# Attention scores of two heads on the two 64-row halves of TensorE's array

## The chip, the cores and the metric

One NeuronCore of a Trainium2 chip runs the whole program in one launch. The metric is the device time of one execution in microseconds (us). The engines are PE (TensorE, the matrix engine), DVE (VectorE), ACT (ScalarE), POOL (GpSimd) and SP (the engine whose queue issues the DMAs here).

## The reference

Input `x` is four sequences of 512 positions and 256 features, with one condition vector for each sequence. Two blocks follow each other. Block 0 is attention with 16 heads of 16 features and a feed-forward layer; its layer norms are modulated by the condition. Block 1 is a state-space layer (S5) and another feed-forward layer. The change touches the attention's score product alone:

```python
scores = jnp.einsum('bhqd,bhkd->bhqk', q, k) / math.sqrt(hd)   # hd = 16
attn = jax.nn.softmax(scores, axis=-1)
out = jnp.einsum('bhqk,bhkd->bhqd', attn, v)
```

## The kernel before, in words

**Precision by stacks.** A score product contracts only 16 features. The kernel splits q and k into a high and a low part (both in the reduced float32 format that TensorE multiplies in one pass) and puts the parts of one head under each other in partitions, so that one matmul sums several partial products. In the kernel before a head's stack has 64 rows (q high, q low twice over, against k in the order that gives four partial products), one row of zeros, and in the second product two more rows that subtract the row maximum (its high and its low part, against rows of ones). `QS` holds the stacks of q for the 16 heads side by side in the free dimension, `KS` those of k; both lie in `STK`.

**Two passes over the scores.** The first product (in the prediction: M, `scores_for_max`) computes scores with queries in partitions, four matmuls of 512 columns for a head into banks 0 to 3; DVE reduces two banks at a time to row maxima (`row_max`, L1069). A turn called MX transposes the maxima of four heads, ACT and DVE split them into two negated parts (`NEGMX`), and SP writes them as rows into the q stacks (`negmax`). The second product (L, `scores_less_max`) computes the scores minus the maximum with keys in partitions, one matmul of 512 columns for a head and a key tile, alternating between banks 4 and 5; ACT takes the exponential out of the bank into `PT` (`exps`, L887). The product with the values (PV, `values`) runs four heads at a time on four 32-column strips of the array into bank 6.

**Steps and frames.** The attention runs in frames, one for each sequence (first, two passes of a loop body called middle, last) and a tail. A frame has 16 steps. Step s does M for one head, L and the exponentials for the four heads of a quad at one key tile, six steps behind (`LAG`), and PV for the step before. On PE the order of a step is L0, M M, L1, the step's first turn, L2, M M, L3, PV, other turns. Turns are the remaining work, listed by step in `turns_of`: LT (transposing the normed input), Q, K, V (projections), MX, OT and OB (transposing the attention's output) and WO (the output projection). All turns share bank 7, so a turn waits until the one before has been copied out. Every engine runs its list in order: a wait at the head of PE's list holds up all that follows it. L of head j waits until the exponential two places earlier has left its bank; M waits until DVE has reduced the same two banks one step earlier.

**The stacks are made by DMA.** ACT and DVE write the projection's high and low part into `SRCQ` and `SRCK`; POOL adds a second copy of k's high part (`dup_turn`). SP then issues four DMAs for a head, two for `QS` and two for `KS` (L422 to L428), and two more for each MX turn (L435). The stack of head 6+s is issued at step s.

After the attention, eight feed-forward frames follow (four for each block), with the S5 layer between them. `W1P`, `W2P`, `HH` and `HL`, which they use, lie over the stacks in `STK`.

Of the kernel before, what the change touches and what calls it, by code (L numbers as in the profile page):

```python
# [25 lines left out]
P = 128  # L26
# [10 lines left out]
ZERO_ROW, MAX_HI, MAX_LO = 64, 65, 66  # L37
P1_ROWS, P2_ROWS = 65, 67
# [95 lines left out]
def cond_seq_kernel(nc, x, vecs, cond, wmod, bgate, wqkv, bv, wo, bo, w1_0, w2_0, b2_0,  # L134
                    b_st, b_sw, c_st, c_sw, w1_1, w2_1, b2_1, out):
    ctx = ExitStack()
    with ctx:
# [11 lines left out]
        SRCK = sb("SRCK", [P, 2, 3, S], F32R)  # L149
# [24 lines left out]
        MX = sb("MX", [P, 2, 4, TT])  # L174
# [5 lines left out]
        QS = STK[0:P2_ROWS, 0:H * S].rearrange("p (h t) -> p h t", h=H)  # L180
        KS = STK[0:P2_ROWS, H * S:2 * H * S].rearrange("p (h t) -> p h t", h=H)
# [12 lines left out]
        W1P = STK[:, 0:4096].rearrange("p (s k n) -> p s k n", s=2, k=KT)  # L194
        HH = STK[:, 4096:8192].rearrange("p (f t) -> p f t", f=FT)
        W2P = STK[:, 8192:12288].rearrange("p (s f n) -> p s f n", s=2, f=FT)
        HL = STK[:, 12288:16384].rearrange("p (f t) -> p f t", f=FT)
# [73 lines left out]
        src_hi, src_dup = sem("src_hi"), sem("src_dup")  # L271
# [122 lines left out]
        def _(sp):  # L394
# [7 lines left out]
            sp.wait_ge(const_ready, 2)  # L402
            for stacks, row, constant in ((QS, ZERO_ROW, 0), (KS, ZERO_ROW, 0), (KS, MAX_HI, 32), (KS, MAX_LO, 32)):
                sp.dma_start(stacks[row:row + 1, :, :].bitcast(F32),
                             ROWS[constant:constant + 1, :].unsqueeze(1).to_broadcast([1, H, S]))\
                    .then_inc(s_const_rows, 16)
# [9 lines left out]
            def stack(b, h):  # L416

                o, r = h // 8, HD * (h % 8)
                alone(sp, src_dup, b * 2 + (o + 1))
                if positive(b):  # L420
                    alone(sp, exp_done, b * 64 + (16 * (h // 4 + 1) - 64))
                nc.sync.dma_start(QS[0:32, h, :].bitcast(F32), SRCQ[r:r + HD, o, :, :].bitcast(F32))\  # L422
                    .then_inc(stack_ready[h], 16)
                nc.sync.dma_start(QS[32:64, h, :].bitcast(F32), SRCQ[r:r + HD, o, :, :].bitcast(F32))\
                    .then_inc(stack_ready[h], 16)
                nc.sync.dma_start(KS[0:32, h, :].bitcast(F32), SRCK[r:r + HD, o, 0:2, :].bitcast(F32))\
                    .then_inc(stack_ready[h], 16)
                nc.sync.dma_start(KS[32:64, h, :].bitcast(F32), SRCK[r:r + HD, o, 1:3, :].bitcast(F32))\  # L428
                    .then_inc(stack_ready[h], 16)

            def negmax(q, turn):

                alone(sp, misc_free, turn + 1)
                for part, row in ((0, MAX_HI), (1, MAX_LO)):
                    nc.sync.dma_start(QS[row:row + 1, 4 * q:4 * q + 4, :].bitcast(F32),  # L435
                                      NEGMX[:, q, part, :].bitcast(F32)).then_inc(negmax_ready[q], 16)

            def frame(b, kind):
                turns = numbered(b, kind)
                for s in range(16):  # L440
# [3 lines left out]
                    if kind != "tail" and s < 10:  # L444
                        stack(b, 6 + s)
                    if kind in ("first", "middle") and s >= 10:
                        stack(b + 1, s - 10)


            def q_stack(h):  # L450
                for row in (0, 32):
                    sp.dma_start(QS[row:row + 32, h, :].bitcast(F32), SRCQ[HD * h:HD * h + HD, 0, :, :].bitcast(F32))\  # L452
                        .then_inc(stack_ready[h], 16)

            def k_stack(h):
                for row, part in ((0, 0), (32, 1)):
# [1147 lines left out]
```

## Time and profile before

| | us |
|---|---|
| three runs | 564.96, 567.21, 573.38 |
| median | 567.21 |
| span of the profiled execution, from first to last instruction | 563.4 |
| shortest run less that span (what lies around it, at least) | 1.6 |
| median less that span | 3.8 |
| attention, from the first row maximum to the last (L1069) | 32.3 to 293.8 |
| busy over the span: PE / DVE / ACT / POOL | 525.9 / 385.5 / 298.6 / 161.6 |

The profile lists the runs' times and the span, not a time of its own for the profiled execution. Its time is therefore read as the span and what lies around it, 565.0 us if it was the shortest run and 567.2 us if it was the median one. PE's busy time counts matmuls from their start to a modelled end, so neighbours overlap in it; what a matmul really takes of PE is read from the distance of two starts.

### The profile page before, as it was taken

The numbers are of one execution on the slowest core, as the hardware profiler recorded it, in microseconds if no ns is written. First come the engines' busy times: TensorE is split into PE (matmuls) and PEld (weight loads), VectorE is DVE, ScalarE is ACT, GpSimd is POOL, SyncE is SP. The second block draws the span as 40 slices with busy tenths as digits, with TensorE's granted clock in tenths as the row PEclk, the third lists the DMA queues.
The fourth block names the chain that finished last, engine by engine and source line by source line (L and its number), as shares of the span: only waits on it lengthen the run. The fifth ranks groups of instructions, "written<-read, shape, count | busy, mean of one in ns | idle before, by whom it ended". The sixth has DMA issues, their size and how long they took to land.

```text
span 563.4 us, 9232 instructions
## 1 busy us (share of the span) xinstructions
PE 525.9 (93%) x3004; PEld 378.2 (67%) x3004; DVE 385.5 (68%) x614; ACT 298.6 (53%) x508; POOL 161.6 (29%) x348
## 2 busy tenths in 40 slices
PE   3678999999999999999998899899999979999996
PEld 3366555455654566545643588698988968898986
DVE  2367777767779776777776446977778896646443
ACT  1222667657567665677677545345424743354442
POOL 3026573301003000474831045405142163031200
PEclk9989999789999999999999999999999989999999
DMA  8964446523344432444202320000000000101011
GB/s 209 311 100 67 83 69 124 102 40 52 64 76 68 66 50 47 73 77 77 38 2 76 101 106 1 1 2 0 0 0 1 1 0 2 39 0 37 1 37 38
DMA packets 20898, 31.55 MB, mean 56 GB/s; under 512 B 5440, under 2 KB 11328, under 8 KB 20096
## 3 DMA queue, kind: packets, MB, share of 16 engines
q1 hardware_dynamic: 20864, 31.12, 26.5%
q8 instruction: 19, 0.31, 0.2%
q14 instruction: 15, 0.12, 0.1%
HBM read 11.83 MB, written 2.10 MB: 25 GB/s over the span
## 4 chain that ended last, share of the span: by engine, by line
PE 76%; DVE 11%; ACT 4%; issue 3%; DMA 2%; SPq 1%; POOL 1%; DVEq 0%; ACTq 0%; POOLq 0%
PE bank L1252 50%; PE banks L1252 22%; DVE STK L1076 3%; DMA WRAW<-in_wqkv 2%; PE banks L368 2%; PE bank L1325 1%; DVE XH L361 1%; DVE STAT L343 1%; ACT STK L956 1%; DVE MX L1069 1%; DVE XN L376 1%; ACT PT L887 1%; DVE X L1200 1%; ACT PT L949 1%; SPq L452 1%
## 5 line engine op out<-in xcount | busy, mean ns | idle before, releaser
L1252 PE MATMUL bank<-STK 128*128 128x256 f32 (+1 forms) x1024 | 214.4, 325 | 5.1 <-ACT PT L887 2.8
L1252 PEld LDWEIGHTS bank<-STK 128*128 128x128 f32 (+1 forms) x1024 | 146.5, 191 | 71.1 <-ACT PT L887 49.6
L887 ACT ACTIVATE PT<-bank 128x512 f32<-128x512 f32 x256 | 148.1, 596 | 64.8 <-PE bank L1252 55.4
L1069 DVE TENSOR_REDUCE MX<-banks 128x2 f32<-128x1024 f32 x128 | 154.9, 1218 | 32.7 <-PE banks L1252 32.0
L1252 PE MATMUL banks<-XN,STK 128*128 128x512 f32 x384 | 101.6, 403 | 0.7 <-ACT STK L956 0.4
L1076 DVE TENSOR_TENSOR STK<-PT,STK 128x512 fp32r<-128x512 f32 (+1 forms) x68 | 57.1, 843 | 63.3 <-ACT STK L956 63.2
L949 ACT ACTIVATE PT<-banks,VEC_SB 128x512 f32<-128x512 f32 x64 | 44.1, 689 | 98.7 <-PE banks L1252 96.6
L1252 PE MATMUL banks<-STK 65*128 65x512 f32 x256 | 83.1, 407 | 2.6 <-DMA STK<-SRCK 2.0
L1252 PEld LDWEIGHTS banks<-XN,STK 128*128 128x128 f32 x384 | 69.2, 191 | 16.9 <-ACT STK L956 3.9
L1252 PE MATMUL bank<-PT,AO 128*32 128x512 f32 x512 | 69.9, 619 | 0.0
L1252 PEld LDWEIGHTS banks<-STK 65*128 65x128 f32 x256 | 49.1, 195 | 9.8 <-issue 2.3
L353 POOL TENSOR_SCALAR VE<-MV 128x4 f32<-128x4 f32 x16 | 7.5, 467 | 159.5 <-DVE MV L347 159.5
L956 ACT ACTIVATE STK<-banks,VEC_SB 128x512 fp32r<-128x512 f32 x64 | 43.6, 682 | 0.0
L547 POOL CAST SRCK<-SRCK 128x512 fp32r<-128x512 f32 x7 | 4.3, 611 | 120.8 <-DVE SRCK L1033 120.8
L1252 PE MATMUL bank<-XN,WQ 128*128 128x512 f32 x96 | 27.4, 427 | 7.1 <-DVE XN L376 5.7
L361 DVE TENSOR_SCALAR XH<-X,MV,RSTD 128x256 f32<-128x256 f32 (+1 forms) x64 | 25.6, 462 | 3.6 <-POOL RSTD L355 3.6
L1252 PEld LDWEIGHTS bank<-XN,WQ 128*128 128x128 f32 x96 | 19.5, 206 | 12.7 <-issue 6.1
L806 POOL TENSOR_TENSOR X<-X,AO 128x1024 f32<-128x1024 f32 (+1 forms) x8 | 19.9, 2482 | 23.7 <-DMA AO<-in_c_sw 23.1
L343 DVE BATCH_NORM_STATS2 STAT<-X 128x6 f32<-128x256 f32 (+1 forms) x64 | 22.3, 409 | 4.7 <-DMA X<-in_x 4.3
L1252 PEld LDWEIGHTS bank<-PT,AO 128*32 128x32 f32 x512 | 10.2, 109 | 21.7 <-issue 14.5
L355 POOL TENSOR_TENSOR RSTD<-VE,MINUS_HALF 128x4 f32<-128x4 f32 x16 | 19.6, 1228 | 1.3
L376 DVE TENSOR_TENSOR XN<-XNF,XN 128x512 fp32r<-128x512 f32 x24 | 16.6, 692 | 0.8
(128 smaller groups left out, 538.5 us busy)
## 6 DMA issues: line engine op xcount, KB each, us to landing
STK<-SRCQ SPq DMA_DIRECT2D x128, 64.0 KB, 2.3
STK<-SRCK SPq DMA_DIRECT2D x128, 64.0 KB, 2.3
PT<-in_wmod SPq DMA_DIRECT2D x1, 2560.0 KB, 13.9
X<-in_x SPq DMA_DIRECT2D x4, 512.0 KB, 13.8
WRAW<-in_w SPq DMA_DIRECT2D x2, 1024.0 KB, 4.9
PT<-in_w SPq DMA_DIRECT2D x2, 1024.0 KB, 7.7
out_y<-X SPq DMA_DIRECT2D x8, 256.0 KB, 2.1
WRAW<-in_wqkv SPq DMA_DIRECT2D x1, 768.0 KB, 10.2
```

What stands on the lines that cost most here:

```text
L343: op = nc.vector.bn_stats(STAT[:, tt, :], x_tile(b, tt))
L355: nc.gpsimd.tensor_tensor(RSTD[:, :], VE[:, :], MINUS_HALF[:, :], ALU.pow).then_inc(ln_rstd, 1)
L361: op = nc.vector.tensor_scalar(XH[:, tt, :], x_tile(b, tt), MV[:, tt, 0:1], RSTD[:, tt:tt + 1], ALU.subtract, ALU.mult)
L368: op = nc.tensor.transpose(into[:, tt * P:(tt + 1) * P], XH[:, tt, k * P:(k + 1) * P], IDENT[:, :])
L376: nc.vector.tensor_tensor(parts_(1, k), full[:, k, :], parts_(0, k).bitcast(F32), ALU.subtract).then_inc(ready, 1)
L806: g.tensor_tensor(x_batch(b), x_batch(b), bias.unsqueeze(1).to_broadcast([P, TT, D]), ALU.add).then_inc(x_bias, 1)
L887: a.activation(PTV[:, kt, j, :], bank[4 + j % 2], ACT.Exp, scale=SCALE).then_inc(exp_done, 1)
L949: a.activation(HF[:, ft % 2, :], bank[UP_BANK + ft % 2], func, bias=vec(b1, ft))
L956: a.activation(HH[:, ft, :], bank[UP_BANK + ft % 2], func, bias=vec(b1, ft)).then_inc(n["h_hi"], 1)
L1069: v.reduce_max(MX[:, (s // 4) % 2, s % 4, 2 * half:2 * half + 2], PS1[:, 2 * half:2 * half + 2, :], AX_X).then_inc(s1_free, 1)
L1076: return v.tensor_tensor(to, raw, hi.bitcast(F32), ALU.subtract)
L1252: return nc.tensor.matmul(out_, lhsT, rhs, start=start, stop=stop, skip_group_check=True)
```

## The change

A head's stack shrinks from 65 or 67 rows to 48 or 50: three partial products (q high with k high, q low with k high, q high with k low) and, in L, the two rows of the maximum. The zero row and the fourth partial product are gone. Two heads now share one column range of `QS` and `KS`: the even head lies in partitions 0 to 49, the odd one in 64 to 113. M works on the two heads of a pair through two steps (two query tiles of both heads a half step), and PE's list alternates L and M on opposite halves. DVE reduces the same number of elements with the same number of instructions, into a rearranged `MX`. The two copies of k's high part by POOL and ACT are gone; SP waits for the projection's turn instead. A head's stack is still four DMAs, of 64, 32, 64 and 32 KB; an MX turn now needs four DMAs. `W1P` and `W2P` move to the half of `STK` that the stacks no longer use; what they wait for is unchanged.

```diff
-ZERO_ROW, MAX_HI, MAX_LO = 64, 65, 66
-P1_ROWS, P2_ROWS = 65, 67
+HALF = P // 2
+PAIRS = H // 2
+P1_ROWS, P2_ROWS = 3 * HD, 3 * HD + 2
...
-        QS = STK[0:P2_ROWS, 0:H * S].rearrange("p (h t) -> p h t", h=H)
-        KS = STK[0:P2_ROWS, H * S:2 * H * S].rearrange("p (h t) -> p h t", h=H)
+        QS = STK[:, 0:PAIRS * S].rearrange("p (u t) -> p u t", u=PAIRS)
+        KS = STK[:, PAIRS * S:2 * PAIRS * S].rearrange("p (u t) -> p u t", u=PAIRS)
...
+            def q_stack(h):
+
+                o, r, row = h // 8, HD * (h % 8), HALF * (h % 2)
+                sp.dma_start(QS[row:row + 32, h // 2, :].bitcast(F32), SRCQ[r:r + HD, o, :, :].bitcast(F32))\
+                    .then_inc(stack_ready[h], 16)
+                sp.dma_start(QS[row + 32:row + 48, h // 2, :].bitcast(F32), SRCQ[r:r + HD, o, 0, :].bitcast(F32))\
+                    .then_inc(stack_ready[h], 16)
...
             def negmax(q, turn):
 
                 alone(sp, misc_free, turn + 1)
-                for part, row in ((0, MAX_HI), (1, MAX_LO)):
-                    nc.sync.dma_start(QS[row:row + 1, 4 * q:4 * q + 4, :].bitcast(F32),
-                                      NEGMX[:, q, part, :].bitcast(F32)).then_inc(negmax_ready[q], 16)
+                for half in range(2):
+                    for part in range(2):
+                        row = HALF * half + P1_ROWS + part
+                        sp.dma_start(QS[row:row + 1, 2 * q:2 * q + 2, :].bitcast(F32),
+                                     NEGMX[8 * half:8 * half + 8, q, part, :].bitcast(F32))\
+                            .then_inc(negmax_ready[q], 16)
...
-            def dup_turn(t, o):
-
-                alone(pool, misc_free, t + 1)
-                g.tensor_copy(SRCK[:, o, 2, :], SRCK[:, o, 0, :].bitcast(F32)).then_inc(src_dup, 1)
...
-            def scores_for_max(b, s, half):
+            def rows_of(h, rows):
+                return slice(HALF * (h % 2), HALF * (h % 2) + rows)
+
+            def scores_for_max(b, s, half, odd):
 
                 n = 32 * b + (2 * s + half)
-                if half == 0:
-                    pe.wait_ge(stack_ready[s], 64 * b + 64)
-                if positive(b) or 2 * s + half >= 2:
+                h, qt = 2 * (s // 2) + odd, 2 * (s % 2) + half
+                if half == 0 and s % 2 == 0:
+                    pe.wait_ge(stack_ready[h], 64 * b + 64)
+                if odd and (positive(b) or 2 * s + half >= 2):
                     pe.wait_ge(s1_free, n - 1)
-                for one in range(2):
-                    qt = 2 * half + one
-                    op = mm(bank[qt], QS[0:P1_ROWS, s, qt * P:(qt + 1) * P], KS[0:P1_ROWS, s, :], True, True)
-                op.then_inc(s1_full, 1)
+                at = rows_of(h, P1_ROWS)
+                op = mm(bank[2 * half + odd], QS[at, h // 2, qt * P:(qt + 1) * P], KS[at, h // 2, :], True, True)
+                if not odd:
+                    op.then_inc(s1_full, 1)
...
-                mm(bank[4 + j % 2], KS[0:P2_ROWS, h, kt * P:(kt + 1) * P], QS[0:P2_ROWS, h, :], True, True)\
+                at = rows_of(h, P2_ROWS)
+                mm(bank[4 + j % 2], KS[at, h // 2, kt * P:(kt + 1) * P], QS[at, h // 2, :], True, True)\
                     .then_inc(s2_full, 1)
+
+            def scores(b, s, pair, has_p1, has_p2):
+
+                for j in (2 * pair, 2 * pair + 1):
+                    if has_p2:
+                        scores_less_max(b, s, j)
+                    if has_p1:
+                        scores_for_max(b, s, pair, 1 - j % 2)
```

PE, a step of a middle frame whose first turn is the Q projection, before. `banks_3` are the banks of M, `bank<-STK` is L, `XN,WQ` the turn, `PT,AO` PV; ISA and REGISTER_ALU rows carry waits.

```order
L1382 ISA
L1252 MATMUL bank<-STK 128x512
L1368 REGISTER_ALU
L1252 MATMUL banks_3<-STK 128x512 x2
L1252 MATMUL bank<-STK 128x512
L1304 REGISTER_ALU
L1308 ISA
L1252 MATMUL bank<-XN,WQ 128x512 x6
```

The two M of a half step stand together between L0 and L1. The same place now:

```order
L1381 ISA
L1247 MATMUL bank<-STK 128x512
L1367 REGISTER_ALU
L1247 MATMUL banks_3<-STK 128x512
L1247 MATMUL bank<-STK 128x512
L1247 MATMUL banks_3<-STK 128x512
L1299 REGISTER_ALU
L1303 ISA
L1247 MATMUL bank<-XN,WQ 128x512 x6
```

The second M has moved behind L1. The half's row maximum on DVE is released by that second M, and L1 stands ahead of it with its wait for an exponential.

SP, the first MX turn of the first frame with the stack behind it, before:

```order
L435 DMA STK<-NEGMX 1x16x128 x2
L422 DMA STK<-SRCQ 32x1x512
L424 DMA STK<-SRCQ 32x1x512
L426 DMA STK<-SRCK 32x1x512
L428 DMA STK<-SRCK 32x1x512
```

The same place now:

```order
L449 DMA STK<-NEGMX 1x8x128 x4
L421 DMA STK<-SRCQ 32x1x512
L423 DMA STK<-SRCQ 16x512
L429 DMA STK<-SRCK 32x1x512
L432 DMA STK<-SRCK 16x512
```

Two of the rows of the maximum became four, each for two heads of a quad; the stack behind them is four DMAs as before.

## Rows read from the trace of the kernel before

**Rows 1.** The page, part 1: busy us (share of the span) xinstructions.
```profile
PE 525.9 (93%) x3004; PEld 378.2 (67%) x3004; DVE 385.5 (68%) x614; ACT 298.6 (53%) x508; POOL 161.6 (29%) x348
```
**Rows 2.** Groups by shape on PE: L, M, PV (count | busy us, mean ns).
```profile
L1252 PE MATMUL bank<-STK 67*128 67x512 f32 x256 | 114.0, 451 | 3.0 <-ACT PT L887 2.8
...
L1252 PE MATMUL banks<-STK 65*128 65x512 f32 x256 | 83.1, 407 | 2.6 <-DMA STK<-SRCK 2.0 <-DVE MX L1069 0.5
L1252 PE MATMUL bank<-PT,AO 128*32 128x512 f32 x512 | 69.9, 619 | 0.0
```
**Rows 3.** Timeline, a step without heavy turn: start, us, engine, line, operation [idle].
```profile
252.62 0.50 PE L1252 MATMUL bank<-STK 67*128 67x512 f32 x1
...
252.96 0.64 PE L1252 MATMUL banks<-STK 65*128 65x512 f32 x2
...
253.80 0.19 PEld L1252 LDWEIGHTS bank<-STK 67*128 67x128 f32 x1 [0.41 <-ACT PT L887]
...
254.52 0.19 PEld L1252 LDWEIGHTS bank<-STK 67*128 67x128 f32 x1 [0.18 <-ACT PT L887]
254.60 0.42 PE L1252 MATMUL bank<-STK 67*128 67x512 f32 x1
...
254.95 1.07 PE L1252 MATMUL bank<-PT,AO 128*32 128x512 f32 x8
...
255.95 0.50 PE L1252 MATMUL bank<-STK 67*128 67x512 f32 x1
```
**Rows 4.** Timeline of the same step, ACT and DVE.
```profile
253.16 2.50 ACT L887 ACTIVATE PT<-bank 128x512 f32<-128x512 f32 x4 [0.83 <-PE bank L1252]
...
253.63 2.40 DVE L1069 TENSOR_REDUCE MX<-banks 128x2 f32<-128x1024 f32 x2 [0.78 <-PE banks L1252]
```
**Rows 5.** Timeline of PE, a step with the Q projection.
```profile
187.50 0.50 PE L1252 MATMUL bank<-STK 67*128 67x512 f32 x1
...
188.54 1.54 PE L1252 MATMUL bank<-XN,WQ 128*128 128x512 f32 x6
189.92 0.40 PE L1252 MATMUL bank<-STK 67*128 67x512 f32 x1
...
191.95 0.50 PE L1252 MATMUL bank<-STK 67*128 67x512 f32 x1
```
**Rows 6.** Timeline of PE, a step with a short turn (OB).
```profile
266.35 0.48 PE L1252 MATMUL bank<-STK 67*128 67x512 f32 x1
...
269.86 0.50 PE L1252 MATMUL bank<-STK 67*128 67x512 f32 x1
```
**Rows 7.** Windows: us, busy us of each engine (x instructions), PEclk, DMA share, GB/s.
```profile
169.15:185.06 15.91, 14.80 (x78) 7.29 (x76) 15.04 (x27) 11.73 (x22) 4.92 (x7) 1.00 0.42 67
185.06:236.81 51.75, 51.53 (x279) 31.40 (x280) 36.58 (x43) 32.70 (x60) 6.03 (x14) 1.00 0.38 62
```
**Rows 8.** The maximum's rows: SP's issue, and DMA landing time for NEGMX.
```profile
267.30 1.17 SPq L435 DMA_DIRECT2D STK<-NEGMX  x2
...
DMA to landing us min/median/max: 1.8/1.8/3.3
```
**Rows 9.** Windows around the fall of the granted clock, and one in the tail.
```profile
104.00:106.00 2.00, 1.33 (x8) 0.76 (x7) 2.00 (x4) 1.25 (x3) 2.00 (x3) 1.00 0.58 96
106.00:108.00 2.00, 2.00 (x11) 0.51 (x11) 1.97 (x4) 1.47 (x3) 0.85 (x1) 0.61 0.53 85
...
306.00:309.00 3.00, 2.14 (x12) 0.67 (x4) 1.94 (x4) 2.89 (x6) 0.00 (x0) 1.00 0.00 0
```
**Rows 10.** Timeline of PE: MX turns of steps 0 and 4, both middle frames.
```profile
97.30 0.27 PE L1320 MATMUL bank<-IDENT,MX 128*16 128x128 f32 x1
...
117.30 0.27 PE L1320 MATMUL bank<-IDENT,MX 128*16 128x128 f32 x1
...
169.18 0.27 PE L1320 MATMUL bank<-IDENT,MX 128*16 128x128 f32 x1
...
185.28 0.27 PE L1320 MATMUL bank<-IDENT,MX 128*16 128x128 f32 x1 [0.58 <-DVE AO L1050]
```

More of the change, by code:

```diff
@@ new lines, in k_stack, with stack @@
+            def k_stack(h):
+                o, r, row = h // 8, HD * (h % 8), HALF * (h % 2)
+                sp.dma_start(KS[row:row + 32, h // 2, :].bitcast(F32),
+                             SRCK[r:r + HD, o, 0:1, :].to_broadcast([HD, 2, S]).bitcast(F32))\
+                    .then_inc(stack_ready[h], 16)
+                sp.dma_start(KS[row + 32:row + 48, h // 2, :].bitcast(F32), SRCK[r:r + HD, o, 1, :].bitcast(F32))\
+                    .then_inc(stack_ready[h], 16)
+            def stack(b, h, k_turn):
+                alone(sp, misc_free, k_turn + 1)
@@ L428, in stack @@
-                nc.sync.dma_start(KS[32:64, h, :].bitcast(F32), SRCK[r:r + HD, o, 1:3, :].bitcast(F32))\
-                    .then_inc(stack_ready[h], 16)
+                q_stack(h)
+                k_stack(h)
             def negmax(q, turn):
                 alone(sp, misc_free, turn + 1)
-                for part, row in ((0, MAX_HI), (1, MAX_LO)):
-                    nc.sync.dma_start(QS[row:row + 1, 4 * q:4 * q + 4, :].bitcast(F32),
-                                      NEGMX[:, q, part, :].bitcast(F32)).then_inc(negmax_ready[q], 16)
+                for half in range(2):
+                    for part in range(2):
+                        row = HALF * half + P1_ROWS + part
+                        sp.dma_start(QS[row:row + 1, 2 * q:2 * q + 2, :].bitcast(F32),
+                                     NEGMX[8 * half:8 * half + 8, q, part, :].bitcast(F32))\
+                            .then_inc(negmax_ready[q], 16)
@@ L438, in frame @@
             def frame(b, kind):
                 turns = numbered(b, kind)
+                k_turns = {s: t for s in range(16) for t, what, _, _ in turns[s] if what == "K"}
                 for s in range(16):
@@ L444, in frame @@
                     if kind != "tail" and s < 10:
-                        stack(b, 6 + s)
+                        before = turn_base(b) - 1
+                        if kind == "first":
+                            before = 3 if 6 + s < 8 else k_turns[2]
+                        stack(b, 6 + s, before)
                     if kind in ("first", "middle") and s >= 10:
[L447 to L456, printed above, removed]
-                    sp.dma_start(KS[row:row + 32, h, :].bitcast(F32),
-                                 SRCK[HD * h:HD * h + HD, 0, part:part + 2, :].bitcast(F32))\
-                        .then_inc(stack_ready[h], 16)
+                        stack(b + 1, s - 10, k_turns[6])
             sp.wait_ge(misc_free, 3)
@@ L870, in _ @@
             turn(3, "K", 0, 0)
-            act.wait_ge(src_hi, 2)
-            a.activation(SRCK[:, 0, 2, :], SRCK[:, 0, 0, :].bitcast(F32), ACT.Copy).then_inc(src_dup, 1)
             act.wait_ge(mrow_mm, 1)
```

65 lines of the change are left out of this document (19 added, 46 removed).

## The prediction

> **What bounds the kernel now.** I read the page's totals first, then PE's groups, then single steps. Over the span PE is listed busy 93%, DVE 68%, ACT 53% [rows 1], but these shares mix stages and the feed-forward frames are not touched. The change touches the 256 matmuls L and the 256 matmuls M of 512 columns, listed at 451 and 407 ns [rows 2]; listed durations overlap, so I take distances of starts instead. Two M together last 0.64 us where one lasts 0.41: the second starts 0.235 us after the first [rows 2, 3]. One such distance is a slot.
>
> The steps are not all bound by the same thing, and the gain is different in each kind.
>
> In a step without a heavy turn the reader is to see a round trip between PE and ACT [rows 3, 4]. L0 starts at 252.62, its exponential at 253.16 (0.54 later), the load for L2 waits for ACT until 253.80, the load for L3 waits for ACT again until 254.52, L3 starts at 254.60, PV 0.35 us behind it, and the next L0 1.00 us behind PV: 3.33 us. PE is listed busy all the time, yet both loads ended a wait for ACT. The distance of the two waits is 0.72 us against 2.50 / 4 = 0.62 us for an exponential, so ACT itself stood idle for about 0.1 us: that is what the two M ahead of L1 cost there.
>
> In a step whose first turn is long, PE is the bound: L0 at 187.50, the projection at 188.54, L2 at 189.92, next L0 at 191.95, 4.45 us [rows 5]. A step with a short first turn lies between, 3.51 us from L0 to L0 [rows 6].
>
> In steps 0 to 3 of a middle frame DVE is the bound: it is busy 15.04 of 15.91 us, with the norm's statistics, the normed input and the row maxima; in the twelve steps behind them it is busy 36.58 of 51.75 [rows 7].
>
> **The change part by part.** Of the 64 attention steps 58 do both L and M. By their turns, 19 of them have a heavy first turn (a Q, K, V or WO turn of 1.4 to 1.7 us, as the 1.38 in [rows 5]), 15 a short one (OT or OB), 16 none or only MX, and 8 are the DVE-bound steps of the two middle frames.
>
> *Pairs on two halves.* No row of before shows two matmuls on different row halves. The nearest row is PV, four matmuls on four column strips: 512 of them, listed at 619 ns each, take 69.9 us of PE together [rows 2], so each takes 0.14 us of it, a quarter of its own length and less. The far end is two M on the same rows, 0.235 us apart. I take the PV end, since there too the parts of the array that are used are disjoint and the banks differ: the second of a pair costs nothing. The Trainium skill, "TensorE: Matmul & The Clock Gate", section "Packing small matmuls — row/col tiling", says that matmuls on different row groups run at once and start about 4 ns apart; no run here shows it yet, and by it the second of a pair would add 0.004 us.
>
> *Heavy steps.* Each half step loses two slots of four: 4 x 0.235 = 0.94 us a step. Against it stands a change of the array's division between pair and turn. The nearest row is the change from L3 to PV, 0.35 us instead of 0.235, so 0.115 [rows 3]; two more of them in a step make 0.23. I take 0.70 a step (bounds 0 and 0.94): 19 x 0.70 = 13.3 us. The Trainium skill, "TensorEngine Tiling (Array Packing)", section "Key Properties", speaks against the change here: changing the tiling mode, not merely the tile, drains the engine. Without that rule and its row this term would be 17.9.
>
> *Short and light steps.* Here the round trip stays: L2 still waits for the first exponential, L3 for the second. Only ACT's idle 0.1 us goes, since L1 is issued two slots earlier and its exponential can follow directly. A light step becomes 3.23 us, and the short turn now fits into the wait ahead of L2, so the 3.51 becomes 3.23 too. 16 x 0.1 = 1.6 and 15 x 0.28 = 4.2 us. Nothing is late next on DVE there: its two reductions are 2.40 of 3.23 [rows 4].
>
> *DVE-bound steps.* The reductions keep their number and size. Nothing gained.
>
> *First six steps of the first frame.* They have M alone, two pairs a step, so at most 12 x 0.235 = 2.8 us; but the first step now needs the stacks of two heads, and those of k are issued one by one, 1.17 us for two DMAs [rows 8]. I take 0 (bounds 1.2 lost, 2.8 gained). POOL's and ACT's copies of k go; the DMAs that follow were queued behind q's on SP, so I count nothing.
>
> *The maximum's rows.* SP issues four DMAs for an MX turn instead of two, 1.17 us more [rows 8], and everything behind them on SP (a head's stack, needed five steps later) is late by as much, which that lead covers. The rows themselves have little lead. The tightest turn: issued at 267.30, the second at 267.89, landing 1.8 us later at 269.69; the L that needs them starts at 269.86, 0.17 us after [rows 6, 8]. Now they land 1.17 later, and the step between is 0.28 shorter: a wait of 1.17 + 0.28 - 0.17 = 1.3 us. The other 15 turns sit two steps ahead as well, mostly with a long step between. I take 2.0 in all (bounds 0 and 16 x 1.3 = 21).
>
> *The clock.* The granted clock fell once in the attention, from 1.00 to 0.61 over 106 to 108 us, that is to the 1.2 GHz level, after PE had been busy for only 1.33 of 2.00 us while it waited for DVE [rows 9]. Its price: from MX of step 0 to MX of step 4 the first middle frame took 117.30 - 97.30 = 20.0 us, the second 16.1 [rows 10], so 3.9 us. The change makes PE emptier everywhere. A light step would stream four slots and PV, as the tail's steps do, and there the clock stayed at 1.00 with PE busy 2.14 of 3.00 [rows 9]. In the DVE-bound steps it would be emptier than that. I take one more fall, at half price since PE waits for DVE there anyway: 2.0 (bounds 0 and the second rival).
>
> **Sum.** 13.3 + 1.6 + 4.2 = 19.1 gained, 2.0 + 2.0 lost: 15.1. The profiled span of 563.4 becomes 548.3. The median lies 3.8 above the span, which is taken as what lies around it: 552 us against 567.2, 2.7% less. With every bound in favour (0.94 a heavy step, no loss, 2.8 in the first frame) the gain is 17.9 + 5.8 + 2.8 = 26.5, hence 541; with 0.50 a heavy step and both losses doubled it is 15.3 - 8.0 = 7.3, hence 560.
>
> **The rivals.**
>
> *The halves do not overlap.* Then each pair takes two slots, the steps keep their length, the two changes of division cost 19 x 0.23 = 4.4 us and the maximum's rows 2.0: 574 at most, 567 at least. For it: no row shows row halves at once. Against it: PV's strips.
>
> *The clock falls again and again (slower).* The mechanism sits on PE between its groups of matmuls: L waits for ACT, M for DVE, and half the streaming is gone, so more stretches look like 104 to 106 us. Each fall costs 3.9 us [rows 10]. Before the clock term the gain is 17.1; it is used up by 4.4 more falls, and from 7.3 on the kernel is slower by 2%. Eight, two in each frame, give 567.2 - 17.1 + 31.2 = 581. For it: one fall already, in a stretch that the change leaves as long but emptier. Against it: the tail at 1.00. The Trainium skill, "TensorE: Matmul & The Clock Gate", section "A second HAM failure mode: psum-queue depth-cycling", describes such a kernel: short idles between groups of matmuls let the clock swing between its levels.
>
> *The gain turns into waits.* The second M of a half, which releases DVE, stands behind L1 or L3, and those wait for exponentials; turns share one bank and wait for DVE's copy. If half of the heavy steps' gain is lost so, 6.6 us go: 559. For it: DVE is at 95% in a quarter of the steps, and its backlog runs on. Against it: DVE's 71% behind them.
>
> *More than the sum.* No drain, no loss at the maximum's rows: 544.
>
> **How the numbers follow.** Forecast 0.45, no overlap 0.17, clock 0.13, waits 0.20, more 0.05. About 2%, 11.3 us, is what a measurement of this kernel can tell from no change (its three runs lie 1.5% apart). Below 555.9 lie four fifths of the forecast and the better case: 0.41. Within 2% lie the rest of the forecast, the waits and most of the case without overlap: 0.42. Above 578.5 lie the clock and a remainder: 0.17. The range reaches from the better end to the top of the case without overlap with some falls of the clock: 543 to 578; the forecast's own range is 544 to 560.
>
> **What the changed profile would show.** Right: an L and the M behind it start a few ns apart; the projection in a step as [rows 5] begins 0.6 to 0.7 us after L0 instead of 1.04, and the step lasts 3.7; light steps last 3.2 and L3 still waits for ACT; DVE keeps its 128 reductions at the same mean; L at the head of a quad ends a wait for NEGMX once or twice. Wrong: starts 0.235 us apart in a pair (no overlap); a granted clock below 1.00 in many slices of the attention; PE idle behind DVE in the steps with projections; or more than three waits for NEGMX.

## The result and the profile after

The changed kernel takes 559.4 us (median of 17 runs, 552.1 to 564.6) against 567.2 (17 runs, 561.0 to 574.1). The granted clock differs from run to run, so the ratio compares the runs within 1.5% of each kernel's fastest: it is 0.987, 95% interval 0.982 to 0.991. That is faster by 1.3%, half of the 2.7% that was forecast, and within 2%. The profiled execution took 561.3 us (its span is 559.5), 1.9 above the median. In every run time and span lie 1.8 to 2.8 us apart, mostly 1.8; the 3.8 of the prediction mixed the median run with the span of a faster one.

The page's totals, and PE's groups L, M and PV (count | busy us, mean ns | idle before), beside [rows 1, 2]:

```profile
PE 505.8 (90%) x3004; PEld 334.9 (60%) x3004; DVE 388.3 (69%) x614; ACT 289.7 (52%) x507; POOL 156.6 (28%) x340
```
```profile
L1247 PE MATMUL bank<-STK 50*128 50x512 f32 x256 | 106.2, 487 | 12.7 <-ACT PT L882 8.1 <-DMA STK<-NEGMX 4.0
...
L1247 PE MATMUL banks<-STK 48*128 48x512 f32 x256 | 99.3, 479 | 2.6 <-DMA STK<-SRCK 1.6 <-DVE MX L1064 0.9
L1247 PE MATMUL bank<-PT,AO 128*32 128x512 f32 x512 | 73.3, 646 | 0.0
```

PE's busy share hardly moves, and M's mean even grows from 407 to 479 ns: the listed length of a matmul that lies beside another does not say what it takes of PE. The idle time ahead of L has gone from 3.0 to 12.7 us.

The halves do work at the same time. PE's timeline of a step with the Q projection, beside [rows 5]:

```profile
179.80 0.50 PE L1247 MATMUL bank<-STK 50*128 50x512 f32 x1
179.80 0.73 PE L1247 MATMUL banks<-STK 48*128 48x512 f32 x2
180.14 0.40 PE L1247 MATMUL bank<-STK 50*128 50x512 f32 x1
180.47 1.65 PE L1247 MATMUL bank<-XN,WQ 128*128 128x512 f32 x6
182.05 0.50 PE L1247 MATMUL bank<-STK 50*128 50x512 f32 x1
182.05 0.73 PE L1247 MATMUL banks<-STK 48*128 48x512 f32 x2
182.39 0.40 PE L1247 MATMUL bank<-STK 50*128 50x512 f32 x1
182.72 1.07 PE L1247 MATMUL bank<-PT,AO 128*32 128x512 f32 x8
183.71 0.49 PE L1247 MATMUL bank<-STK 50*128 50x512 f32 x1
```

L and the first M start together; the projection begins 0.67 us after L0 instead of 1.04. But from pair to pair, and from pair to projection, it is 0.33 to 0.34 us, not 0.235, and the step lasts 3.91 us, not 3.7. From the projection's start to L2 it is now 1.58 us, where [rows 5] have 1.38. The Trainium skill, "TensorE: Matmul & The Clock Gate", section "Packing small matmuls — row/col tiling", gives 4 ns between starts on different row groups; the trace agrees (0.01 us or less).

Where the rest went is seen from the starts of L0. This table adds up the 58 steps by kind, from the traces' starts. "Two DMAs" is an experiment below.

| us, profiled execution | before | after | two DMAs | forecast change |
|---|---|---|---|---|
| up to the first L0 | 57.0 | 59.1 | 57.0 | 0 |
| 19 heavy steps | 90.9 | 83.1 | 83.2 | -13.3 |
| 15 short | 55.9 | 55.1 | 51.3 | -4.2 |
| 16 light | 54.4 | 53.2 | 50.9 | -1.6 |
| 8 DVE-bound | 35.1 | 32.7 | 32.5 | 0 |
| tail, first to last L0 | 16.7 | 19.6 | 17.8 | 0 |
| last L0 to the end | 253.3 | 256.6 | 257.0 | 0 |
| span | 563.4 | 559.5 | 549.6 | -15.1, with +4.0 for rows and clock |

The 2.4 us of the DVE-bound steps are no gain of the change: the profile before has a long fall of the clock in those of the first middle frame (106.4 to 116.7 us), the one after a short fall of 3.4 us in each middle frame.

An undisturbed light step is 3.10 us (was 3.33), a short one 3.19 (3.52); yet their sums hardly fall here, to 108.3 us together, because single ones are 4 to 5 us long. How much is lost so differs: the profiles of two experiments below with the same four DMAs (POOL's wait, order of the second M) have 105.1 and 106.7. The waits on PE's weight load and PE for the maximum's rows (engine, line, releaser: us in all, times, longest) are a part of it, before, then after:

```profile
PEld bank L1252 <- DMA STK<-NEGMX: 0.8, 1, 0.8
```
```profile
PEld bank L1247 <- DMA STK<-NEGMX: 7.5, 6, 2.4
PE bank L1247 <- DMA STK<-NEGMX: 4.0, 3, 1.9
```

The weight load's 7.5 us are not all lost. Before, its one wait of 0.84 us cost nothing: the load stands as long behind PV where it waits for no rows ("issue").

```profile
266.31 0.09 PEld L1320 LDWEIGHTS bank<-IDENT,MX 128*16 128x16 f32 x1 [0.84 <-issue]
```
```profile
269.86 0.19 PEld L1252 LDWEIGHTS bank<-STK 67*128 67x128 f32 x1 [0.84 <-DMA STK<-NEGMX]
```

What PE itself stood idle is 4.0 us in three waits, 1.9 of it in a DVE-bound step.

The worst one, on PE and on SP's queue: the four DMAs are issued one behind the other from 257.71 on, 2.73 us in all (two took 1.17, [rows 8]), and L waits until 261.61. It is the turn that the prediction calls the tightest.

```profile
257.71 2.73 SPq L449 DMA_DIRECT2D STK<-NEGMX  x4
```
```profile
259.04 1.07 PE L1247 MATMUL bank<-PT,AO 128*32 128x512 f32 x8
261.61 0.49 PE L1247 MATMUL bank<-STK 50*128 50x512 f32 x1 [1.50 <-DMA STK<-NEGMX]
```

The other loss is the clock. The granted clock in 40 slices of the span (tenths of full speed), before, then after: in the attention and the tail it fell twice before and six times now (two of the six share the slice of 6, one is cut in two by a slice's edge and shows as 9). Before, the falls began at 34.8 and 106.4 us; after, at 54.0, 105.2, 170.0, 231.5, 292.9 and 299.7, that is one in the first frame, one in the DVE-bound steps of each middle frame, one in the last frame, and two in the tail and behind it.

```profile
PEclk9989999789999999999999999999999989999999
```
```profile
PEclk9999999899998999789996999999999989999999
```

The window of 12 us from the last L0 on, into the feed-forward layer (us, busy of PE, PEld, DVE, ACT, POOL, clock, DMA share, GB/s), before, then after: full speed there before, 0.71 now, that is mostly the 1.2 GHz level.

```profile
310.08:322.08 12.00, 9.54 (x51) 5.25 (x48) 4.63 (x7) 6.95 (x11) 0.00 (x0) 1.00 0.25 62
```
```profile
302.90:314.90 12.00, 9.87 (x40) 4.50 (x36) 2.23 (x4) 4.15 (x7) 0.00 (x0) 0.71 0.05 13
```

### The profile page after: what moved, and what is told of

Same layout as the page of the kernel before. It is cut to its first block, busy times and chain, and to the rows that moved or that the text cites. A ratio compares the mean times of both kernels' runs of the same rounds, so it can differ in the third digit from the quotient of the medians.

```text
span 559.5 us, 9224 instructions
## 1 busy us (share of the span) xinstructions
PE 505.8 (90%) x3004; PEld 334.9 (60%) x3004; DVE 388.3 (69%) x614; ACT 289.7 (52%) x507; POOL 156.6 (28%) x340
## 4 chain that ended last, share of the span: by engine, by line
PE 68%; DVE 14%; ACT 6%; issue 4%; SPq 3%; DMA 3%; POOL 1%; DVEq 0%; ACTq 0%; POOLq 0%
PE bank L1247 47%; PE banks L1247 16%; DVE STK L1071 2%; DVE MX L1064 2%; PE banks L369 2%; ACT PT L882 2%; DMA STK<-NEGMX 2%; PE bank L1320 2%; SPq L449 1%; DVE XN L377 1%; DVE STAT L344 1%; DVE XH L362 1%; ACT STK L951 1%; DMA PT<-in_wmod 1%; ACT AO L917 1%
## 5 line engine op out<-in xcount | busy, mean ns | idle before, releaser
L1247 PE MATMUL bank<-STK 128*128 128x256 f32 (+1 forms) x1024 | 206.6, 334 | 14.8 <-ACT PT L882 8.1
L1247 PEld LDWEIGHTS bank<-STK 128*128 128x128 f32 (+1 forms) x1024 | 141.6, 191 | 96.3 <-ACT PT L882 61.9
L882 ACT ACTIVATE PT<-bank 128x512 f32<-128x512 f32 x256 | 139.1, 596 | 64.8 <-PE bank L1247 63.3
L1247 PE MATMUL banks<-XN,STK 128*128 128x512 f32 x384 | 102.8, 406 | 1.1 <-ACT STK L951 0.9
L1247 PE MATMUL banks<-STK 48*128 48x512 f32 x256 | 99.3, 479 | 2.6 <-DMA STK<-SRCK 1.6
L1247 PEld LDWEIGHTS banks<-XN,STK 128*128 128x128 f32 x384 | 69.7, 193 | 18.6 <-ACT STK L951 4.2
L1247 PE MATMUL bank<-PT,AO 128*32 128x512 f32 x512 | 73.3, 646 | 0.0
L1247 PEld LDWEIGHTS banks<-STK 48*128 48x128 f32 x256 | 39.9, 190 | 6.0 <-issue 4.4
L1247 PE MATMUL bank<-XN,WQ 128*128 128x512 f32 x96 | 28.7, 440 | 7.0 <-DVE XN L377 4.2
L551 POOL COPY AO<-AO 128x128 f32<-128x128 f32 x32 | 8.9, 321 | 76.3 <-PE bank L1247 76.0
L1247 PEld LDWEIGHTS bank<-XN,WQ 128*128 128x128 f32 x96 | 18.6, 207 | 15.5 <-issue 8.2
L377 DVE TENSOR_TENSOR XN<-XNF,XN 128x512 fp32r<-128x512 f32 x24 | 18.6, 774 | 0.8
```

The costliest lines, as they stand in the source:

```text
L377: nc.vector.tensor_tensor(parts_(1, k), full[:, k, :], parts_(0, k).bitcast(F32), ALU.subtract).then_inc(ready, 1)
L882: a.activation(PTV[:, kt, j, :], bank[4 + j % 2], ACT.Exp, scale=SCALE).then_inc(exp_done, 1)
L1247: return nc.tensor.matmul(out_, lhsT, rhs, start=start, stop=stop, skip_group_check=True)
```

## The experiments

Each comparison has its own runs of the kernel before on the same chip. Their medians on the four chips used are 564.9, 565.4, 567.6 and 568.5, so kernels that ran on different chips are compared by their ratios. Theories: (1) the clock; (2) the four DMAs for the maximum's rows; (3) POOL meeting DVE in the first frame; (4) the M behind L1; (5) the change between products of at most 64 rows and of more.

### Without the overlap

```diff
-                return slice(HALF * (h % 2), HALF * (h % 2) + rows)
+                return slice(0, rows)
```

with stacks, DMAs and columns to match.

> Every head's stack lies on rows 0 to 49, so no two products of a pair lie on different rows; order, DMAs and everything else as in the change (the stacks' columns are laid out anew). The prediction's mechanism (the two halves work at the same time): a pair goes back to two slots of about 0.24 us plus nothing else, light steps go from about 3.1 us back to 3.4 to 3.5, K steps from 3.8 to 4.4 and the time from 559 to between 567 and 574. If the gain has come from elsewhere (fewer DMAs, shorter stacks, POOL's earlier copies): within 2 us of 559 us, with light steps still at 3.1.

597.4 us (four runs, 587.9 to 599.4) against 564.9, above the 567 to 574 that were expected. Its fastest run is 36 us above the fastest of the change. The overlap is the source of the gain, and more than that: without it the change is far slower than the kernel before. Light steps went back to between 3.32 and 3.49, about as expected. The same Q step shows one part of this:

```profile
213.37 0.50 PE L1250 MATMUL bank<-STK 50*128 50x512 f32 x1
213.71 0.39 PE L1250 MATMUL banks<-STK 48*128 48x512 f32 x1
213.95 0.40 PE L1250 MATMUL bank<-STK 50*128 50x512 f32 x1
214.19 0.40 PE L1250 MATMUL banks<-STK 48*128 48x512 f32 x1
214.51 1.65 PE L1250 MATMUL bank<-XN,WQ 128*128 128x512 f32 x6
216.09 0.50 PE L1250 MATMUL bank<-STK 50*128 50x512 f32 x1
216.42 0.40 PE L1250 MATMUL banks<-STK 48*128 48x512 f32 x1
```

Between products of the same kind it is 0.24 us, but from M to the projection 0.32 and from L to the product behind it 0.33. A step with a Q or K turn lasts 4.85 us, 0.4 more than before, with the same number of products. A second part is the clock (0.951 in the profile, with one fall of 24 us in the first frame); why it fell so long there, with PE listed busy in all of it (23.90 of 23.90 us), I can't say.

### One row fewer

The kernel before, with M at 64 rows instead of 65; the row left out holds zeros.

```diff
-P1_ROWS, P2_ROWS = 65, 67
+P1_ROWS, P2_ROWS = 64, 67
```

> The kernel before with one number changed: M contracts 64 rows instead of 65 (the row of zeros is left out of M), L still 67. Theory 5, going from a product of at most 64 rows to one of more rows and back exposes a weight load: 0.33 us instead of 0.235 from start to start, at the change and once more behind it. Then a step with a K turn (4.44 us from L0 to L0) becomes 0.3 to 0.6 us longer although nothing more is computed, a light step 0 to 0.3, and the time goes from 565 to 572 to 590. Rival, the length of 4.85 in the kernel with one half came from its order or layout: 4.44 as before, 565 us.

610.2 us against 567.6: ratio 1.077 (1.069 to 1.085). The direction was right, the size far under. PE's Q step, beside [rows 5]:

```profile
213.23 0.51 PE L1252 MATMUL bank<-STK 67*128 67x512 f32 x1
213.67 0.73 PE L1252 MATMUL banks<-STK 64*128 64x512 f32 x2
214.33 0.50 PE L1252 MATMUL bank<-STK 67*128 67x512 f32 x1
214.66 1.54 PE L1252 MATMUL bank<-XN,WQ 128*128 128x512 f32 x6
216.04 0.39 PE L1252 MATMUL bank<-STK 67*128 67x512 f32 x1
216.37 0.73 PE L1252 MATMUL banks<-STK 64*128 64x512 f32 x2
217.03 0.49 PE L1252 MATMUL bank<-STK 67*128 67x512 f32 x1
217.45 1.06 PE L1252 MATMUL bank<-PT,AO 128*32 128x512 f32 x8
218.44 0.49 PE L1252 MATMUL bank<-STK 67*128 67x512 f32 x1
```

At full clock L0 to projection is 1.43 us instead of 1.04, the step 5.21 instead of 4.45, a light one 3.83 to 3.95 instead of 3.33. From L to M it is 0.33 to 0.44 us, and two M last 0.73 together instead of 0.64 [rows 3], so the product behind a change is late as well. The tail, which has no M, is unchanged (16.7 us, and 253.4 to the end). Not all of the 43 us is this: in the profile two steps of the first frame took 7.0 and 7.5 us in a fall of the clock of 13.7. So theory 5 stands in its prices: crossing between up to 64 rows and more costs about 0.1 us at the change and again behind it, and the row of zeros in the kernel before avoided it. That an exposed weight load is the reason, as the theory has it, was not shown. The Trainium skill, "TensorEngine Tiling (Array Packing)", section "Key Properties", says that changing the tiling mode, not only the tile, drains the engine; the trace agrees.

### Turns on 64 rows

The change, with Q and K turns over half of the rows.

```diff
-                    op = parts(at_bank, [(lambda p, k=k: WQV[:, p, k, c0:c0 + P], lambda q, k=k: XN[:, q, k, :])
+                    op = parts(at_bank, [(lambda p, k=k: WQV[0:HALF, p, k, c0:c0 + P], lambda q, k=k: XN[0:HALF, q, k, :])
```

> The change with the Q and K turns contracting only the first 64 of 128 rows of each tile (half of the features are left out of q and k; the number of products and columns stays). Theory 5, at the heavy steps the missing gain is the change between 64-row products and the turn's 128 rows: the steps with a Q or K turn go from 3.92 and 4.05 to 3.5 to 3.75 at full clock, the others stay. If it is VectorE, ScalarE or the bank of the turns that holds these steps: 3.9 and 4.05 as they are.

One run, 554.5 us with a span of 552.7. The first part of a Q step:

```profile
178.49 0.50 PE L1247 MATMUL bank<-STK 50*128 50x512 f32 x1
178.50 0.49 PE L1247 MATMUL banks<-STK 48*128 48x512 f32 x1
178.83 0.39 PE L1247 MATMUL bank<-STK 50*128 50x512 f32 x1
178.83 0.39 PE L1247 MATMUL banks<-STK 48*128 48x512 f32 x1
179.07 1.07 PE L1247 MATMUL bank<-XN,WQ 64*128 64x512 f32 x4
```

Pair to projection is now 0.24 us. Steps with a Q turn went from 3.92 to 3.6, with a K turn from 4.05 to 3.75 (3.55 to 3.77 in all); the others stayed. So at least 0.3 us of a Q or K step is the two changes of division, not the 0.23 that the prediction took off. The V and WO steps were not tested so.

### Two DMAs again

A strided row pair takes both halves in one DMA; both parts stay. (The counts that wait for these DMAs are halved to match.)

```diff
-                for half in range(2):
-                    for part in range(2):
-                        row = HALF * half + P1_ROWS + part
-                        sp.dma_start(QS[row:row + 1, 2 * q:2 * q + 2, :].bitcast(F32),
-                                     NEGMX[8 * half:8 * half + 8, q, part, :].bitcast(F32))\
-                            .then_inc(negmax_ready[q], 16)
+                for part in range(2):
+                    row = P1_ROWS + part
+                    sp.dma_start(QS[row:row + HALF + 1:HALF, 2 * q:2 * q + 2, :].bitcast(F32),
+                                 NEGMX[:, q, part, :].bitcast(F32)).then_inc(negmax_ready[q], 16)
```

> The change with the rows of the maximum written by two DMAs as in the kernel before, each to one row of both halves at once; both parts of the maximum stay, and so does all computation. Theory 2, the number of DMAs (SP issues them one behind the other at 0.70 us): the waits for those rows fall from 7.5 us to 3 or less, and the time from 559 to about 552, as without the low part. If the second instruction on VectorE or the low part itself was the cost: 558 to 560.

552.0 us against 567.6, ratio 0.975 (0.969 to 0.980). SP's DMAs of the line (count: ns min/median/max), after the change, then here:

```profile
L449 SPq DMA_DIRECT2D STK<-NEGMX x64: 623/634/1420, 53.9 to 287.5; - x64
```
```profile
L448 SPq DMA_DIRECT2D STK<-NEGMX x32: 495/557/582, 51.7 to 277.5; - x32
```

No wait of PE for these rows is left, and on its weight load one of 0.9 us, about as before; light and short steps give the 8.1 us that the table shows (110.3 to 102.2, where the forecast had 104.5 in the end). From 0.987 to 0.975 is some 7 us, the most that a single edit gave back. Only a part of it is the waits themselves: the granted clock rose too, in the median run from 0.966 to 0.976. That the median is 552, as forecast for the change, is chance: in the table the heavy steps gain 5.6 us less than forecast and the way from the tail on takes 4.8 longer, while short, light and DVE-bound steps gain 4.9 more.

### High part only

Here the low part is left out, with its DMAs, its rows in both stacks and the second instruction on DVE; two DMAs remain. Of the edit, the constant:

```diff
-P1_ROWS, P2_ROWS = 3 * HD, 3 * HD + 2
+P1_ROWS, P2_ROWS = 3 * HD, 3 * HD + 1
```

> Leaves out the low part of the negated maximum: one row instead of two, two DMAs instead of four for each transposed maximum, and no second instruction on VectorE. Theory 2, the four DMAs and their issue one after the other hold the first exponent scores of a quad: the waits of TensorE's weight load for those rows (7.5 us in all, 6 of them) go to 2 us or less, and the time from 559 to about 554. If only the clock counts: the waits shorten, the falls stay, and the time is 557 to 560.

551.3 us, ratio 0.977 (0.972 to 0.982); PE does not wait for the rows (its weight load once, 0.8 us). The same as with two DMAs of both parts, so it is the number of DMAs and not DVE's second instruction.

### Filled: repeated products

```diff
+                if kind == "first":
+                    return (1, 1) if 2 <= s <= 5 else (0, 0)
+                if kind == "middle":
+                    return (2, 2) if s < 2 else (1, 1) if s < 5 else (0, 0)
+                if kind == "last":
+                    return (1, 0) if s in (1, 2, 5, 6, 13, 14) else (0, 0)
+                return (2, 0) if 1 <= s <= 4 else (0, 0)
```

> The change with 52 added pairs at most of the first score product a frame, repeated into the same bank with the same values, in the steps in which TensorE waits most (first frame steps 2 to 5, middle frames 0 to 4, some of the last and of the tail). Theory 1, the clock: the changed kernel loses 6 to 9 us to falls that the kernel before did not have, at stretches in which TensorE stands empty; filled, most of these falls are gone, the mean clock goes from 0.966 to 0.98 or more and the time from 559 to about 553. Theory 2, the missing gain lies in waits for the maximum's rows and for VectorE: the added products cost their own time or nothing, and it stays at 559 to 564.

552.5 us, ratio 0.978 (0.974 to 0.982) where the change has 0.987: some 5 us less on equal terms (the medians alone, from different chips, are 7.0 apart). It is as theory 1 had it: more matmuls, less time. Steps 0 to 4 of both middle frames, L0 to L0, after the change, then filled:

```profile
94.92:115.16 20.24, 16.43 (x100) 5.93 (x96) 18.23 (x31) 13.15 (x25) 4.93 (x7) 0.92 0.44 104
159.82:179.80 19.98, 16.88 (x100) 6.20 (x96) 18.07 (x31) 13.16 (x25) 4.92 (x7) 0.91 0.29 50
```
```profile
91.58:111.20 19.62, 18.45 (x128) 8.32 (x124) 18.24 (x31) 13.08 (x25) 4.93 (x7) 1.00 0.45 105
155.81:175.43 19.62, 18.27 (x128) 8.16 (x124) 18.18 (x31) 13.08 (x25) 4.92 (x7) 1.00 0.29 51
```

PE busy 81 to 84% and a fall in each; then 93 to 94%, none, and the five steps take 0.4 to 0.6 us less with 28 matmuls more. In the attention and the tail PE stood at the half level for 34.1 us after the change and for 13.7 in this one, as in the kernel before. What a us at that level costs can be read from the change's own 17 runs, whose mean clocks differ (552.1 us at 0.981, 562.6 at 0.954): a line through them gives 0.36 us for each (an estimate; the time at the half level is taken as twice what the clock lacks of 1, times the span). The waits for the rows are still there (8.6 us on the weight load).

### Two DMAs and the added products

The two edits above together.

> Two DMAs for the rows of the maximum and the added products of the filled kernel together. If clock and rows are two losses beside each other (7 us each, alone): 546 to 548 us, mean clock 0.985. If they are one loss seen twice (the waits for the rows are what empties TensorE ahead of the falls): 551 to 552.

550.7 us, ratio 0.971 (0.966 to 0.976). From the change's 0.987 the products alone take 0.9%, two DMAs alone 1.2%, both together 1.5%. The time is near the second theory's forecast, so the two look like one loss in part seen twice, but with intervals of half a percent each a plain sum of 2.1% is not ruled out. Two things blur it further: the added products themselves take about 0.95 us in steps 0 and 1 of each middle frame (3.18 to 3.65 us a step), and a fall in the first frame came back (steps 8 and 9 at 4.55 and 4.40 us).

### The tail alone filled

Two DMAs as above, and:

```diff
+                return (2, 2) if kind == "tail" and 1 <= s <= 4 else (0, 0)
```

> Two DMAs for the maximum's rows, and products added in the tail alone: two repeated pairs behind each half step of its steps 1 to 4. Theory 1, the tail's fall of the clock: from the last step's first L to the end every profiled kernel of the change takes 256 to 257 us where the kernel before takes 253.3, with a granted clock of 0.69 to 0.81 in the tail's last stretch where the kernel before has 1.00. With more streaming there the fall at 291 us goes, that distance becomes 253 to 254 and the time goes from 552 to 548 or 549. If those 3 us come from something else (the products ahead of the feed-forward layer, the new place of its weights): 256 to 257 as now, and 552 to 555 us.

550.2 us (546.2 to 550.5), ratio 0.971 (0.966 to 0.975), where 548 or 549 was expected. The window behind the last L0, with two DMAs alone, then here:

```profile
292.60:304.60 12.00, 10.46 (x40) 4.85 (x36) 1.97 (x4) 3.57 (x6) 0.00 (x0) 0.65 0.01 3
```
```profile
293.36:305.36 12.00, 9.31 (x48) 4.86 (x45) 3.94 (x7) 6.73 (x11) 0.00 (x0) 0.95 0.22 68
```

The tail is at full speed, a short fall remains behind it, and the way to the end is 255.4 us instead of 257.0 (253.3 before; 253 to 254 was expected). The tail's own steps pay 0.8 us of that for the added products (18.6 against 17.8 from first to last L0). So the clock has a share in the longer way to the end; the rest of it, 2.1 us, is open but for that short fall, and of the 1.9 us between the medians the ranges (546.2 to 550.5, 548.7 to 553.8) leave the size open.

### POOL waits in the first frame

```diff
+                    if kind == "first" and s == 4:
+                        pool.wait_ge(xn_ready, 4)
```

> POOL waits for VectorE's fourth normalized tile before its gate bias in the first frame, so that its copies no longer run beside VectorE's two-input splits of 1.64 and 1.69 us. Theory 3, that meeting costs the first frame its gain: the splits go back to about 0.69 us, steps 2 to 5 of the first frame become 2 us or more shorter in sum, the fall at 54 us goes, and the time goes from 559 to about 556. Otherwise: 559 us, the first frame's end unmoved.

559.7 us, ratio 0.989 (0.985 to 0.994): no change against 559.4. What was to be removed was in the profiled execution of the change: POOL, then DVE's split of the normed input with two inputs, 0.69 us in the kernel before.

```profile
44.96 2.68 POOL L737 TENSOR_TENSOR GATE_A<-GATE_A,AO 128x512 f32<-128x512 f32 x2
```
```profile
46.55 1.64 DVE L377 TENSOR_TENSOR XN<-XNF,XN 128x512 fp32r<-128x512 f32 x1
```

The high-part kernel, without any wait of POOL, shows the same two with DVE a little earlier:

```profile
46.27 1.68 POOL L735 TENSOR_TENSOR GATE_A<-GATE_A,AO 128x512 f32<-128x512 f32 x1 [0.52 <-ACT GATE_A L906]
```
```profile
46.13 0.69 DVE L377 TENSOR_TENSOR XN<-XNF,XN 128x512 fp32r<-128x512 f32 x1
```

In these rows who starts first keeps the other out: there POOL takes 1.68 instead of 1.27 and DVE its 0.69. The filled kernel, the one with two DMAs and the one with another order of the second M, none with a wait of POOL, have 0.69 too. The first L0 was at 59.1 in the one and at 55.2 in the other. The meeting is real but a matter of the single execution, and not what holds the median. The Trainium skill, "SBUF — State Buffer", section "SBUF: two separate sides", describes a port pair that VectorE and GpSimd hold for a whole instruction; these rows agree.

### Order of the second M

```diff
-                for j in (2 * pair, 2 * pair + 1):
-                    if has_p2:
-                        scores_less_max(b, s, j)
-                    if has_p1:
-                        scores_for_max(b, s, pair, 1 - j % 2)
+                if has_p2:
+                    scores_less_max(b, s, 2 * pair)
+                if has_p1:
+                    scores_for_max(b, s, pair, 1)
+                    scores_for_max(b, s, pair, 0)
+                if has_p2:
+                    scores_less_max(b, s, 2 * pair + 1)
```

> The change with PE's order in a half step as L, M odd, M even, L, so that no M stands behind the second L and its wait for an exponential. Theory 4, VectorE is held up by that M: its row maxima start earlier, and the time goes from 559 to about 556. If the place of the M plays no part: 559 to 561 us, with the same step lengths. If a pair of L and M must be issued in turn to lie beside each other: steps longer, above 562.

558.1 us (553.7 to 558.6), ratio 0.983 (0.977 to 0.990), which can't be told from the change's 0.987; undisturbed steps have the same length (3.10, 3.19, 3.92, 4.05). Theory 4 explains nothing that shows.

### Two DMAs and POOL's wait, with and without the added products

The edits above, put together.

> Two DMAs for the maximum's rows, the added products and POOL's wait together. If POOL's meeting with VectorE in the first frame still costs there (with the rows mended its fall of the clock at 52 to 63 us is what is left): steps 8 and 9 of the first frame go from 4.55 and 4.40 to 3.10 and 3.95, and the time from 550.7 to 547 or 548. If that fall only moves to another place: 550 to 551.

> The same without the added products. Theory 1, emptiness of TensorE sets the falls: the middle frames' first steps have falls again (103 and 168 us), clock about 0.972 to 0.978, and the time is 2 to 4 us above the kernel with them (550 to 552). If the added products do nothing once rows and POOL are mended: the same time within 1 us.

551.1 and 551.0 us, ratios 0.973 (0.968 to 0.978) and 0.974 (0.968 to 0.980). The first went the rival's way: the fall at 62 us shrank and steps 7 to 9 took 11.4 us (12.7 without POOL's wait, 10.2 without added products). In the second the falls in the middle frames came back as theory 1 had it (clock 0.963 to 0.981, against 0.978 to 0.984 with the products), yet the medians are equal: with the rows mended, what the products save they cost.

## Why the prediction was wrong in size

**Pairs on two halves: right.** Starts 0.01 us apart or less, and 36 us between the fastest runs of the change (552.1) and of its form without overlap (587.9).

**Heavy steps: the step that failed first.** I took 0.70 us a step with 0.115 for a change of division. Measured are 7.8 / 19 = 0.41 a step (a Q step 0.53, a K step 0.39). The price is not paid once: the product behind the change is late too. In the Q step the two changes cost 0.40 us instead of 0.23: 0.67 from L0 to the projection and from L2 to PV, where two slots less would be 0.57, and 0.20 more from the projection to L2. Taking the changes away from the Q and K steps gives 0.85 and 0.69 against the kernel before. The row that I took the price from, L3 to PV in [rows 3], is one change; that a second product pays again could have been read beside it: 0.34 us from L0 to M, where the M behind it comes 0.235 later. Missing: 5.5 us. It is not all accounted for: a K step falls 0.14 behind a Q step for no reason that was found, and the six WO steps, which gained least (0.32 on average), were not tested.

**Short and light steps: right in kind, low in size, and then buried.** Undisturbed they gain 8.1 us (with two DMAs) against my 5.8; in the profile of the changed kernel only 2.0 of it arrives.

**The maximum's rows: mis-sized, mostly by what comes with the wait.** I took 2.0 us from the tightest turn alone. That turn cost 1.5 on PE, where I had 1.3. But there were six waits on the weight load, "more than three" in the words of the forecast, and three on PE, 4.0 us: a step that is 0.2 to 0.5 us shorter takes lead from every turn, and SP's four DMAs took up to 2.73 us. Writing the rows by two DMAs gives back some 7 us, more than the waits. The rest goes with the clock: at the median the time at the half level falls from 38 to 26 us, which at 0.36 is 4.3 (an estimate as above). In the profile a fall began 0.3 us behind the wait that ended at 231.2 us; the kernel with another order of the second M has that wait, and no fall there, so a wait does not bring a fall each time.

**The clock: also mis-sized.** One more fall at half price was forecast; four more came, in the first frame, in DVE-bound steps, in the last frame and in the tail. The prediction had also counted one fall before where the trace has two; the other began at 34.8 us. My argument against it, the tail at 1.00 in [rows 9], failed in that very place: with L0 and L1 on different halves the tail's streaming is shorter still, and every profiled kernel of the change whose tail had few or no added products fell there. From the last L0 to the end it is 3.3 us more, which I had at nothing; filling the tail gave back 1.6 of it. The clock rival's sign, slower, did not come: the 3.9 that the rival put on each fall was the price of one of 10.2 us, and four of the six are 3.4 long. At 0.36 us each, the 34.1 us at the half level cost some 12 us in the profile, where the 13.7 before cost 5. Over whole executions the 17 runs of the change have 38 us at the half level on average, the kernel before 20 in its 44 runs beside the experiments: 18 more, or 6 to 7 us (an estimate), where I had 2.0. The Trainium skill, "TensorE: Matmul & The Clock Gate", section "A second HAM failure mode: psum-queue depth-cycling", spoke for this rival; falls in stretches of short idles are what the trace has, four more of them.

**First frame, POOL's copies: counted at nothing.** The profiled execution lost 2.1 us there (first L0 at 59.1 us); most profiles of the experiments did not (55.2 to 57.0; 58.6 with turns on 64 rows).

**The gain turns into waits** named the time, 559, by luck: the M behind L1 holds nothing up. (The 544 of the best case leaves out the 2.0 us of the clock as well; with it the sum is 545.)

**Together** (an estimate from the pieces above): of the 15.1 us forecast, 5.5 are missing in the heavy steps and some 4.5 go to more falls of the clock than I allowed for, short and light steps give 2.3 more, and that leaves 7.4 where the medians have 7.8. The waits for the rows themselves, outside the DVE-bound step, came to the 2 us that I took.

Most of what rows and clock cost can be had back: two DMAs give 0.975, and with an added filling of the tail 0.971 of the time before, the fastest here, though not to be told from its neighbours. The heavy steps' 5.5 us stay lost, most of them as long as the turns use 128 rows. Open is what decides in which stretch the next fall of the clock comes once one is filled, and the long fall without overlap.

## What to carry to other kernels

A matmul with at most 64 rows between others with more was dear here (512 columns each): pad with rows of zeros, or put all that is short side by side, and count each crossing twice. When steps get shorter, recount the lead of every transfer that was timed against the old steps, all turns and not the tightest, and its issues on one queue. A gain on the matrix engine in stretches where another engine is the bound leaves it emptier, and the clock can take a part of it back, also in the stretch behind.

## What the runs showed of the hardware

- One row of zeros more or less in 256 matmuls (65 against 64 rows) moved the kernel by 43 us: 567.6 to 610.2.
- Two short products on row halves start within 0.01 us, and pairs that follow each other behind a change of division 0.33 to 0.40 us apart, where products of one division are 0.24 apart.
- A DMA from 16 partitions into two rows 64 partitions apart is issued in 0.56 us, like one into a single row, and replaces two.
- Repeating 100 matmuls whose results are not needed anew made the kernel some 5 us faster (ratio 0.987 to 0.978) while the mean granted clock rose from 0.966 to 0.985.
